# The order of staged expert-weight copies: up parts issued in front of pending down parts, owners looked up at once

**Profiler page.** How to read it: one execution, slowest core, us unless ns; L and a number is a source line. 1 busy time by engine, 2 the same in 40 slices (tenths; PEclk the granted TensorE clock), 3 DMA queues, 4 the chain that set the end, 5 groups by cost and what they waited for, 6 DMA issues and landing times.

```text
span 238.0 us, 4703 instructions
## 1 busy us (share of the span) xinstructions
PE 215.3 (90%) x1891; PEld 132.2 (56%) x1891; DVE 106.1 (45%) x319; ACT 66.7 (28%) x127; POOL 16.1 (7%) x31
## 2 busy tenths in 40 slices
PE   6999999887999999999999999989999999529992
PEld 2478567664786545556464678667485444303451
DVE  5300518889964504222023378449618533502332
ACT  4413645411003822020204530057222222102220
POOL 4006000000702000000000000310000000000000
PEclk9999999999999799999999999785999999967999
DMA  5999999069788539599999999903994983999402
GB/s 152 417 412 423 417 421 409 12 190 380 319 347 312 220 92 423 213 396 394 396 419 425 424 426 418 385 10 85 368 420 189 339 361 121 325 418 378 173 12 55
DMA packets 11544, 72.00 MB, mean 302 GB/s; under 512 B 1565, under 2 KB 2013, under 8 KB 4996
## 3 DMA queue, kind: packets, MB, share of 16 engines
q1 hardware_dynamic: 11364, 71.58, 76.1%
q10 hardware_dynamic: 160, 0.13, 0.2%
HBM read 71.38 MB, written 0.33 MB: 301 GB/s over the span
## 4 chain that ended last, share of the span: by engine, by line
PE 61%; DMA 4%; DVE 4%; ACT 2%; issue 2%; SPq 1%; POOL 1%; DVEq 0%
PE bank L1100 59%; DMA stage_up_a<-in_w_exp 4%; PE bank L1566 1%; DVE arena L929 1%; PE bank L1408 1%; POOL arena L425 1%; SPq L374 1%; ACT L504 1%; ACT prob_hi L630 0%; SPq L375 0%; DVE w_proj L1093 0%; DVE resid L829 0%; PE bank L1463 0%; DVE arena L846 0%; DVE ring L846 0%
## 5 line engine op out<-in xcount | busy, mean ns | idle before, releaser
L1100 PE MATMUL bank<-w_exp,x_slot 128*32 (+1 forms) x120 | 27.7, 615 | 7.4 <-DMA stage_up_a<-in_w_exp 7.1
L1100 PE MATMUL bank<-ring,arena 128*32 128x256 f32 (+1 forms) x336 | 29.2, 452 | 1.4 <-DVE arena L929 1.3
L1100 PE MATMUL bank<-mean_w 128*128 128x512 bf16 x91 | 27.6, 442 | 1.0 <-POOL mean_w L405 1.0
L1100 PEld LDWEIGHTS bank<-w_exp,x_slot 128*32 128x32 f32 x120 | 6.7, 113 | 23.8 <-issue 23.2
L1100 PEld LDWEIGHTS bank<-ring,arena 128*32 128x32 f32 x336 | 12.8, 110 | 11.0 <-issue 8.2
L1100 PEld LDWEIGHTS bank<-mean_w 128*128 128x128 bf16 x91 | 9.6, 109 | 13.4 <-issue 6.9
L1100 PE MATMUL bank<-extra,x_slot 128*32 128x512 f32 x32 | 16.8, 673 | 0.0
L929 DVE COPY arena<-bank 128x512 f32<-128x512 f32 x8 | 5.2, 685 | 23.7 <-PE bank L1408 23.7
L1038 DVE TENSOR_TENSOR arena<-bank,arena 128x512 f32<-128x512 f32 (+1 forms) x7 | 4.8, 690 | 24.2 <-PE bank L1100 24.2
L1100 PE MATMUL bank<-normed,w_qkv 128*128 128x320 f32 x48 | 13.9, 440 | 0.0
L1100 PE MATMUL bank<-w_exp,arena 128*32 (+1 forms) x120 | 13.4, 382 | 0.3
(11 more groups left out here) (235 smaller groups left out, 400.3 us busy)
## 6 DMA issues: line engine op xcount, KB each, us to landing
ring<-in_w_exp SPq DMA_DIRECT2D x24, 1024.0 KB, 10.6
w_exp<-in_w_exp SPq DMA_DIRECT2D x8, 1536.0 KB, 18.8
extra<-in_w_exp SPq DMA_DIRECT2D x6, 1024.0 KB, 7.9
stage_down<-in_w_exp SPq DMA_DIRECT2D x12, 512.0 KB, 6.1
ring<-in_w_exp SPq DMA_DIRECT2D x8, 512.0 KB, 8.7
extra_up<-in_w_exp SPq DMA_DIRECT2D x3, 1024.0 KB, 10.3
stage_up_a<-in_w_exp SPq DMA_DIRECT2D x2, 1024.0 KB, 10.7
stage_up_c<-in_w_exp SPq DMA_DIRECT2D x2, 1024.0 KB, 11.7
```

What stands on the lines that cost most here:

```text
L1100: return nc.tensor.matmul(o, w, x, start=start, stop=stop, **kw)
```

**Timings so far.**

| | us |
|---|---|
| median of 3 runs | 238.69 (236.78 to 240.66) |
| the profiled execution, its own time | 239.87 |
| span of its trace | 238.0 |
| TensorE matmul busy | 215.3 (90%) |
| VectorE busy / ScalarE busy | 106.1 / 66.7 |
| mean granted TensorE clock | 0.957 of full |
| DMA | 72.00 MB, mean 302 GB/s |

**Task.**

```python
scores = softmax(x @ gate_w.T)
topk_ids, topk_w = _grouped_topk(scores)
combine = zeros((T, 8)).at[arange(T)[:, None], topk_ids].add(topk_w)
gu = einsum('th,eih->tei', x, w13_weight)          # 2 * 512 wide: gate, up
act = silu(gu[..., :512]) * gu[..., 512:] * combine[:, :, None]
out = einsum('tei,ehi->th', act, w2_weight)        # back to 256
```

**Patch.** All twelve owners are looked up before the wait on `xslot1_mm`. The up copies 7 to 9 are issued when the up products of unit 3 are done, in front of the down copy 6; the up copies 10 and 11 when those of unit 4 are done, in front of the down copies 7 to 9. The waits of the up copies on `up1_mm` and of the down copies on `down1_mm` keep their values.

```diff
+            def look_up(k):
+                m = COPIES[k][2]
+                owner[k] = sp.value_load(more_expert[0:1, m:m + 1], min_val=0, max_val=E1 - 1)
+
             def copy_up(k):
-                u, i, m = COPIES[k]
-                owner[k] = sp.value_load(more_expert[0:1, m:m + 1], min_val=0, max_val=E1 - 1)
                 sp.dma_start(up_buf[k % STAGES], a["w_exp1"][bass.ds(owner[k], 1), :, 0:4 * F1]).then_inc(ld_up[k % STAGES], 16)
...
             for k in range(STAGES):
+                look_up(k)
                 copy_up(k)
+            for k in range(STAGES, len(COPIES)):
+                look_up(k)
             sp.wait_ge(xslot1_mm, 4)
             for k in range(STAGES):
                 copy_down(k)
-            later = range(STAGES, len(COPIES))
-            for u in sorted({COPIES[k - STAGES][0] for k in later}):
-                mine = [k for k in later if COPIES[k - STAGES][0] == u]
-                sp.wait_ge(up1_mm, u + 1)
-                for k in mine:
+            later = [[k for k in range(STAGES, len(COPIES)) if COPIES[k - STAGES][0] == u] for u in range(2, 5)]
+            sp.wait_ge(up1_mm, 3)
+            for k in later[0]:
+                copy_up(k)
+            for n in range(1, 3):
+                sp.wait_ge(up1_mm, n + 3)
+                for k in later[n]:
                     copy_up(k)
-                sp.wait_ge(down1_mm, u + 1)
-                for k in mine:
+                sp.wait_ge(down1_mm, n + 2)
+                for k in later[n - 1]:
                     copy_down(k)
+            sp.wait_ge(down1_mm, 5)
+            for k in later[2]:
+                copy_down(k)
```

**After the run.** Run time went down by 2.6%.

The changed kernel takes 231.53 us (median of 4 runs, 231.21 to 231.97) against 238.13 us for the kernel before in the same comparison (4 runs, 236.78 to 240.66). The ratio is 0.9742, with a 95% interval of 0.9689 to 0.9796: faster, by 6.6 us in the medians. One run of the kernel before, 240.66 us, counts as slow (over 1.5% above its fastest) and is left out of the ratio, which therefore is not the quotient of the two medians. The profiled executions took 239.87 and 231.44 us, with spans of 238.0 and 229.7 us.

The account below looks back on a forecast made before the run. TensorE was taken to set the pace of the last 50 us. Gains of 5.5 us of wait and 2.6 us of slow clock, 8.1 us, less 0.7 us for a small new wait, led to 231.3 us, range 228.5 to 234.3.

Parts of the forecast that it names:

- When the copies leave and land: Sixth unit's three up copies: leave from about 195.5 us, last near 197, landing near 207, 11.6 us for 3 MB.
- The wait: TensorE's idling before the sixth unit's up products shrinks from 7.2 to about 1.7 us, a gain of 5.5 us.
- The clock: Sixth unit's up products, 5.99 us at 0.60 of the clock, return to full clock, a gain of 2.6 us.
- A small new wait: Down parts and seventh unit's up parts, behind on the same queue, come just in time; 0.7 us taken off.
- The two terms: At the sixth unit's up products: 5.5 us of wait and 2.6 us of slow clock, 8.1 us.
- the way to no change: Parts put behind come late, idle TensorE some 5 us, clock falls again; ends at 236 us; chance within 2% 0.11.

**Why the prediction was right.**

The tokens are worked off in seven units of 128 rows. For a unit's up products the sync engine's queue copies up parts of expert weights (1 MB each) from HBM, and for its down products down parts (0.5 MB each), into buffers that earlier units have left free; the sixth unit needs three such pairs and the seventh two.

The main cause of the outcome is the place of the up copies in the queue. The sync engine issues copies in program order, and before the change it stood in a wait for the third unit's down products while the sixth unit's up buffers were already free. With the new order alone, the owners still looked up beside each copy, the last stretch of the kernel (from the end of the fourth unit's down products to the last output add) fell from 28.98 to 21.83 us; the change as a whole brings it to 21.17. With the early look-ups alone, in the old order, it was 27.26. So the order is worth 6.1 to 7.2 of the 7.81 us and the look-ups 0.7 to 1.7, by which of the two is counted first.

Of the Trainium skill, "DMA: Bandwidth & Descriptors", section "Anatomy of one DMA — SWDGE (gpsimd) path", says that a semaphore wait is sat out on the issuing sequencer and not by the transfer engines. That section describes copies issued by GpSimd; the copies here are the sync engine's, and this trace agrees for them, with engines 14% busy in the 3.4 us of that wait before and 72% busy in the same stage after.

The prediction was 231.3 us, in a range of 228.5 to 234.3, and 231.53 was measured. Point by point:

- **When the copies leave and land.** It set the first issue of the sixth unit's up copies at the end of the fourth unit's up products, three issues in 1.4 us, and the landing 11.6 us after the first. Measured from that end (194.90): the third issue at 1.2 us, the landing at 11.4 us.
- **The wait.** It forecast that 1.7 us would be left of the sixth unit's wait of 7.2; the trace shows 1.66.
- **The clock.** It took 2.6 us for the return of the full clock; the sixth unit's products went from 5.99 to 3.64 us, 2.35.
- **A small new wait.** It took off 0.7 us for a wait on the copies behind; none came. The seventh unit's two up copies left at 201.78 and 202.30 and landed 8.3 and 10.2 us later, at 212.5 at the latest, when TensorE asked for them at 213.3. The margin was 0.8 us.

The two terms held and add up: the wait lost 5.5 us and the products 2.35, which is the 7.8 us of the stretch. Its sum of 7.4 us stands beside that, and beside 6.6 in the medians, whose runs of before scatter by 4 us. That the time itself came within 0.3 us is in part luck: the forecast started from 238.69 us, where the kernel before then had a median of 238.13, and its terms were read from a run of 239.87 us, so that the two traces lie 8.4 us apart and the medians 6.6.

What it did not say is how far both terms hang on the second move, the seventh unit's up copies in front of the sixth unit's down copies. It booked the wait and the slow clock as gains of the sixth unit's copies. With only those copies moved, the sixth unit waited 1.2 to 1.9 us, but the seventh then waited 4.5 to 4.7 us, its products fell to 0.59 to 0.61 of the clock, and the stretch was still 28.1 to 28.3 us. With only the seventh unit's copies moved it was 26.1.

And with TensorE kept busy by 32 useless matmuls in the old wait, the sixth unit's products did run at full clock, 3.57 us instead of 5.99, yet the stretch fell by 0.26 us alone, because the seventh unit then waited 1.81 us. In the old order the slow clock was nearly free: it covered the late copies of the next unit, which landed at 221.2 us, 0.5 us before TensorE asked for them. That danger was in the prediction, as the way to no change (parts put behind come late and idle TensorE again), and the runs show it is what happens when half of the change is made. In the whole change the second move takes it away.

One size stays open. In the old order, a down part and three up copies landed 13.4 and 13.5 us after the first issue where the owners were looked up beside the copies (the kernel before, and the same with TensorE kept busy), and 11.1 and 11.2 where they were looked up early (the look-ups alone, and with the seventh unit's copies moved). The pace of issue with look-ups, 1.09 us a copy instead of 0.51, costs 2.3 us there; 1.7 of them are the later leaving of the third up copy. In the new order it costs hardly anything: three up copies at 1.09 us landed in 11.4 us, against 11.3. The engines were 95% busy at 302 GB/s in one stage of the old order and 98% at 408 GB/s in the same stage of the new; what slowed them was not tried.

**What to carry to other kernels.**

In a queue that issues in program order, sort the issues by the time at which each one's buffer comes free and each one's data is needed, and look first for a wait that stands in front of a copy whose own condition is already met. Follow the transfers through to the end of the chain: here either half of the reordering alone left a wait of about 4.5 to 4.9 us, moved to the next unit or left where it was, and only both together brought the 7.8 us. And price a fall of the clock by what waits behind it: full clock in front of a late copy was worth 0.26 us, by one trace each, where the row of the slow products alone would have said 2.4.

**What the runs showed of the hardware.**

Waits of TensorE for a copy of 1.2 to 2.3 us ended with the granted clock still at full, in six traces; those of 4.5 to 7.1 us, in five, all had the products behind them partly at the lower level, with means of 0.59 to 0.72 in the stages of those products. Where in the wait the clock fell differed: with a wait of 4.91 us the mean inside it was still 1.00 and the fall came behind, with one of 4.68 us it was 0.81, and with one of 4.47 us 0.75. Of the Trainium skill, "TensorE: Matmul & The Clock Gate", section "Part 1: The HAM clock gate", says the clock of an idle engine drops to 1.2 GHz, half of full; the 0.59 to 0.72 of these stages lie between that level and full, as stages do that it covers only in part.

The scatter of times was large in the old order and with half of the new one (236.6 to 243.5 us for the kernel before, 235.2 to 243.2 with the sixth unit's copies alone in front), and 0.8 us in the four runs of the changed kernel. The long wait and the slow clock behind it do not by themselves explain that: with TensorE kept busy in the wait, the longest wait left was 1.81 us in the trace, and four runs still took 235.8 to 243.2 us; and one of the four runs of the new order with the look-ups beside the copies took 236.04 us, the others 231.7 to 232.1. Part of the scatter lies ahead of the change, where the mean granted clock from 160 to 185 us was 0.87 to 1.00 by the trace and the fourth unit's up products ended from 192.9 to 198.1 us. What makes it was not tested.
